# Two attention layers on eight cores: who fills the stacked rows of the first queries and keys

**Trace summary.** How to read it: one execution, slowest core, us unless ns; L and a number is a source line. 1 busy time by engine, 2 the same in 40 slices (tenths; PEclk the granted TensorE clock), 3 DMA queues, 4 the chain that set the end, 5 groups by cost and what they waited for, 6 DMA issues and landing times.

```text
span 655.0 us, 7606 instructions; the slowest of 8 cores (645.0 to 655.0 us)
## 1 busy us (share of the span) xinstructions
PE 607.5 (93%) x2447; PEld 424.1 (65%) x2447; DVE 489.7 (75%) x778; ACT 514.0 (78%) x1081; POOL 449.3 (69%) x318
## 2 busy tenths in 40 slices
PE   6998889999989999998999999999988999797996
PEld 3556667777767767775777776777665566464552
DVE  1997788887877778677788787487567887797544
ACT  1687888999889998879989978867678787476471
POOL 2900788876457877776878855766778899699381
PEclk7996899999999999999999999999979999899798
DMA  8900000000000000000000000000000000000001
GB/s 233 317 14 0 1 1 2 1 2 1 0 2 0 1 2 1 0 2 0 3 0 1 1 1 0 2 1 1 1 1 0 1 1 1 33 2 16 17 16 48
DMA packets 4999, 11.78 MB, mean 18 GB/s; under 512 B 800, under 2 KB 1120, under 8 KB 4448
## 3 DMA queue, kind: packets, MB, share of 16 engines
q1 hardware_dynamic: 4960, 11.31, 5.4%
HBM read 9.21 MB, written 2.10 MB: 17 GB/s over the span
## 4 chain that ended last, share of the span: by engine, by line
PE 67%; DVE 19%; ACT 8%; issue 4%; DMA 2%; SPq 0%; ACTq 0%
PE mx L487 11%; DVE negmax L924 8%; PE st L515 8%; PE acc_own L535 7%; PE acc_own L536 7%; PE acc_own L537 7%; PE acc L550 4%; PE acc L551 4%; ACT mx L759 3%; PE acc L627 3%; PE acc L628 2%; DVE p_hi L954 2%; DVE nm_cols L938 2%; PE acc L624 2%; ACT e_t L793 2%
## 5 line engine op out<-in xcount | busy, mean ns | idle before, releaser
L429 POOL TENSOR_TENSOR p_lo<-e_t,p_hi 128x512 fp32r<-128x512 f32 x227 | 290.4, 1295 | 153.0 <-DVE p_hi L954 76.2
L924 DVE TENSOR_REDUCE negmax<-mx 128x1 f32<-128x512 f32 x368 | 249.2, 686 | 102.6 <-PE mx L487 101.1
L759 ACT ACTIVATE mx<-mx,negmax 128x512 f32<-128x512 f32 x240 | 159.8, 666 | 46.7 <-DVE negmax L924 43.6
L793 ACT ACTIVATE e_t<-st 128x512 f32<-128x512 f32 x256 | 153.6, 601 | 21.6 <-PE st L515 20.6
L487 PE MATMUL mx<-k_stack,q_stack 96*128 96x512 f32 x368 | 153.5, 426 | 14.6 <-ACT mx L759 12.7
L435 POOL TENSOR_TENSOR p_lo<-e,p_hi 128x1024 fp32r<-128x1024 f32 x51 | 120.9, 2400 | 25.0 <-ACT p_hi L830 15.1
L487 PEld LDWEIGHTS mx<-k_stack,q_stack 96*128 96x128 f32 x368 | 70.6, 192 | 59.2 <-ACT mx L759 33.1
L954 DVE TENSOR_REDUCE p_hi<-e_t 128x512 fp32r<-128x512 f32 x159 | 107.2, 675 | 2.0 <-ACT e_t L793 2.0
L515 PE MATMUL st<-q_stack,k_stack 98*128 98x512 f32 x256 | 105.1, 412 | 3.4 <-ACT e_t L793 2.9
L535 PE MATMUL acc_own<-p_hi,xt_hi 128*128 128x512 f32 x256 | 106.2, 415 | 1.0 <-DVE y L977 1.0
L536 PE MATMUL acc_own<-p_hi,xt_lo 128*128 128x512 f32 x256 | 101.5, 397 | 0.0
(11 more groups left out here) (130 smaller groups left out, 727.3 us busy)
## 6 DMA issues: line engine op xcount, KB each, us to landing
xt_raw<-in_xt SPq DMA_DIRECT2D x4, 1024.0 KB, 14.6
x_own<-in_x SPq DMA_DIRECT2D x4, 512.0 KB, 12.7
x_oth<-in_x SPq DMA_DIRECT2D x4, 512.0 KB, 15.9
out<-y SPq DMA_DIRECT2D x8, 256.0 KB, 2.4
w_vn_sb<-in_w_vn SPq DMA_DIRECT2D x1, 256.0 KB, 5.1
w_v_sb<-in_w_v SPq DMA_DIRECT2D x1, 256.0 KB, 10.9
w_all_sb<-in_w_all SPq DMA_DIRECT2D x1, 128.0 KB, 2.3
w_fgh_sb<-in_w_fgh SPq DMA_DIRECT2D x1, 96.0 KB, 7.2
```

The costliest lines, as they stand in the source:

```text
L429: eng.tensor_tensor(p_lo[:, t % RING, :], e_t[:, t % RING, :], p_hi[:, t % RING, :].bitcast(F32), ALU.subtract).then_inc(lo_ok["pool"], 1)
L759: eng.activation(row_bank(k), row_bank(k), ACT.Exp, bias=negmax[:, kind, s, c:c + 1], accum_out=lpart[:, kind, s, c:c + 1]).then_inc(rowsu ...
L793: eng.activation(e_t[:, t % RING, :], st[:, t % 2, :], ACT.Exp).then_inc(exp_ok, 1)
L924: eng.tensor_reduce(negmax[:, maxima_of(unit), s, c:c + 1], row_bank(k), AX.X, ALU.max, negate=True)\
```

**Starting point.**

- time, median of 3 (lowest to highest): 657.06 us (656.81 to 657.41)
- the profiled execution: its time, its span on the slowest core: 656.81 us, 655.0 us
- spans of the eight cores: 645.0 to 655.0 us
- mean granted TensorE clock of the cores: 0.965 to 0.977
- busy over the span: TensorE, VectorE, ScalarE, GpSimd: 93%, 75%, 78%, 69%
- busy from 20 to 50 us, of 30: TensorE, VectorE, ScalarE, GpSimd: 26.98, 29.19, 22.61, 12.45 us
- chain that ended last: TensorE, VectorE, ScalarE: 67%, 19%, 8%

**Computes.**

```python
x: (4, 256, 64, 64)                      # N = 4096 pixels, 256 channels, D = 32
# layer 0
q = einsum('dc,bcn->bdn', q_weight, xf); k = einsum('dc,bcn->bdn', k_weight, xf)
v = einsum('oc,bcn->bon', v_weight, xf)
attn = softmax(einsum('bdi,bdj->bij', q, k), axis=-1)
x = gamma[0] * einsum('bcj,bij->bci', v, attn) + x
# layer 1: f, g, h are projections of x to 32 rows with biases
attn = softmax(einsum('bcq,bck->bqk', f, g), axis=-1)
x0 = einsum('bck,bqk->bcq', h, attn)
x = gamma1[0] * (einsum('bcn,oc->bon', x0, wv) + bv[:, None]) + x
```

**Modification.** The weights are stacked as (k, k, q, g, h) instead of (q, k, g, h). For a block of the core's own half of the pixels (n < NOWN) the projection uses the columns k, k, q, so that the keys come out twice; for a block of the other half it uses k, q, g, h. For own blocks one eviction of ScalarE fills both high rows of the keys. For other blocks GpSimd copies the keys' high rows, and for all blocks it copies the queries' high rows. VectorE makes only the two low parts. The transposed x is loaded after all of x, and GpSimd begins its splits at the sixth block.

```diff
-        w_all_sb = sb("w_all_sb", [P, CT, 4 * D])
+        w_all_sb = sb("w_all_sb", [P, CT, 5 * D])
...
             for i in range(1, NBLK):
                 load_x(ARRIVAL[i])
-                if i in (2, 4, 6):
-                    load_xt(i // 2 - 1)
+            for i in range(3):
+                load_xt(i)
...
-            for i in range(XT_FIRST):
+            def copy_qk(i):
+
+                cut = at(ARRIVAL[i])
+                eng.wait_ge(qk_hi, 2 * i + 2)
+                if ARRIVAL[i] >= NOWN:
+                    eng.tensor_copy(ks[D:2 * D, cut], ks[0:D, cut].bitcast(F32)).then_inc(k_copied, 1)
+                    eng.wait_ge(k_copied, sum(n >= NOWN for n in ARRIVAL[:i + 1]))
+                eng.tensor_copy(qs[2 * D:3 * D, cut], qs[0:D, cut].bitcast(F32)).then_inc(q_copied, 1)
+                eng.wait_ge(q_copied, i + 1)
+
+            for i in range(NBLK):
+                if i > NBLK - 3:
+                    eng.wait_ge(xt_ok, i - NBLK + 3)
+                copy_qk(i)
+                if i >= NBLK - 3:
+                    split_xt(i - NBLK + 3)
+            for i in range(3, XT_FIRST):
                 split_xt(i)
...
             def project_qk(i):
                 n = ARRIVAL[i]
-                rows = (2 if n < NOWN else 4) * D
+                cols = slice(0, 3 * D) if n < NOWN else slice(D, 5 * D)
+                rows = cols.stop - cols.start
                 eng.wait_ge(x_in[n], 16)
                 if i >= 2:
-                    eng.wait_ge(qk_lo, 4 * (i - 1))
+                    eng.wait_ge(qk_lo, 2 * (i - 1))
                 for k in range(CT):
-                    mm = eng.matmul(st[0:rows, i % 2, :], w_all_sb[:, k, 0:rows], x_of(n)[:, k, :],
+                    mm = eng.matmul(st[0:rows, i % 2, :], w_all_sb[:, k, cols], x_of(n)[:, k, :],
                                     start=(k == 0), stop=(k == CT - 1))
...
             for i in range(NBLK):
-                eng.wait_ge(qk_lo, 4 * (i + 1))
+                eng.wait_ge(qk_lo, 2 * (i + 1))
+                eng.wait_ge(q_copied, i + 1)
+                if ARRIVAL[i] >= NOWN:
+                    eng.wait_ge(k_copied, sum(n >= NOWN for n in ARRIVAL[:i + 1]))
...
             def stack_hi(i):
...
-                for r, to in enumerate((qs, ks)):
-                    eng.activation(to[0:D, at(n)], st[r * D:(r + 1) * D, i % 2, :], ACT.Copy).then_inc(qk_hi, 1)
+                eng.activation(ks[0:k_rows, at(n)], st[0:k_rows, i % 2, :], ACT.Copy).then_inc(qk_hi, 1)
+                eng.activation(qs[0:D, at(n)], st[q_from:q_from + D, i % 2, :], ACT.Copy).then_inc(qk_hi, 1)
...
             def stack_lo(i):
                 n = ARRIVAL[i]
-                cut = at(n)
-                for r, (to, lo, copy) in enumerate(((qs, 1, 2), (ks, 2, 1))):
-                    eng.wait_ge(qk_hi, 2 * i + r + 1)
-                    eng.tensor_tensor(to[lo * D:(lo + 1) * D, cut], st[r * D:(r + 1) * D, i % 2, :],
-                                      to[0:D, cut].bitcast(F32), ALU.subtract).then_inc(qk_lo, 1)
-                    eng.tensor_copy(to[copy * D:(copy + 1) * D, cut], to[0:D, cut].bitcast(F32)).then_inc(qk_lo, 1)
+                cut, q_from = at(n), 2 * D if n < NOWN else D
+                eng.wait_ge(qk_hi, 2 * i + 1)
+                eng.tensor_tensor(ks[2 * D:3 * D, cut], st[0:D, i % 2, :], ks[0:D, cut].bitcast(F32),
+                                  ALU.subtract).then_inc(qk_lo, 1)
+                eng.wait_ge(qk_hi, 2 * i + 2)
+                eng.tensor_tensor(qs[D:2 * D, cut], st[q_from:q_from + D, i % 2, :], qs[0:D, cut].bitcast(F32),
+                                  ALU.subtract).then_inc(qk_lo, 1)
```

More of the change, by code:

```diff
@@ L324, in build @@
         qk_psum, qk_hi, qk_lo = sem("qk_psum"), sem("qk_hi"), sem("qk_lo")
+        q_copied, k_copied = sem("q_copied"), sem("k_copied")
         u_psum, u_hi, u_ok = sem("u_psum"), sem("u_hi"), sem("u_ok")
@@ L742, in stack_hi @@
                 eng.wait_ge(qk_psum, i + 1)
+                q_from, k_rows = (2 * D, 2 * D) if n < NOWN else (D, D)
                 if n >= NOWN:
                     eng.activation(gh0[:, at(n - NOWN)], st[2 * D:4 * D, i % 2, :], ACT.Copy)
-                for r, to in enumerate((qs, ks)):
-                    eng.activation(to[0:D, at(n)], st[r * D:(r + 1) * D, i % 2, :], ACT.Copy).then_inc(qk_hi, 1)
+                eng.activation(ks[0:k_rows, at(n)], st[0:k_rows, i % 2, :], ACT.Copy).then_inc(qk_hi, 1)
+                eng.activation(qs[0:D, at(n)], st[q_from:q_from + D, i % 2, :], ACT.Copy).then_inc(qk_hi, 1)
             def split_u(m):
@@ L1130 @@
     shared = {
-        "w_all": by_channel(L0_conv_q_weight, L0_conv_k_weight, L1_conv_wg, L1_conv_wh),
+        "w_all": by_channel(L0_conv_k_weight, L0_conv_k_weight, L0_conv_q_weight, L1_conv_wg, L1_conv_wh),
         "w_fgh": by_channel(L1_conv_wf, L1_conv_wg, L1_conv_wh),
```

**Predicted.** The prediction took VectorE to bound the opening and TensorE to bind next. Four passes saving 1.6 us and the opening's end saving 2.3 sum to 3.9 us, giving 653.2 us, range 650.6 to 656.6.

**Effect.** The kernel now needs 1.5% less time.

| | before | after |
|---|---|---|
| time, median | 657.14 us | 647.55 us |
| the profiled execution: its time, its span on the slowest core | 656.81, 655.0 us | 646.63, 644.8 us |
| spans of the eight cores | 645.0 to 655.0 us | 638.7 to 644.8 us |
| mean of the cores' spans, profiled execution | 650.6 us | 643.5 us |
| transpose of the first maxima starts, mean of the cores | 58.4 us | 51.3 us |

The ratio is 0.9848, 95% interval 0.9831 to 0.9864: the kernel is 1.5% faster, about 9.6 us by the medians, where 3.9 us were forecast. Times are medians over all executions; ratios, and the spans and clocks further down, leave out the few in which the cores of one die ran slower (after the change one of four, 694.15 us, without which the median is 647.21 us; with the twelve copies on VectorE and with two matmuls more also one of four each, and two of thirteen of the kernel before).

What follows compares the result with a forecast made beforehand.

Steps and rivals of the forecast that it cites:

- VectorE binds the opening: Opening, up to the transpose of the first maxima at 60.62 us: VectorE sets the pace; its copies cost 10.4 us over eight blocks.
- one or two copies a pass cost GpSimd less than 2 us: Opening passes: GpSimd's one or two 32x512 copies take below 2 us a pass, and it stands idle otherwise.
- TensorE binds next, at 5.4 us a pass: Opening passes after the change: TensorE sets the pace at 5.4 us, read from the pass from 38.97 to 44.38 us.
- 1.6 was forecast: Four opening passes from 21.17 to 44.38 us: 23.2 us become 21.6 at 5.4 us each, saving 1.6 us.
- ScalarE needs about 4.5 us a pass: Opening passes: ScalarE needs about 4.5 us for four exponentials and two or three evictions.
- the end of the opening, behind these four passes, gains 2.3 us: End of the opening, 44.38 to 60.62 us: 16.2 us become 13.9, saving 2.3 us.
- the second pass begins as before, near 21.2 us: Start of the opening: what lands first does not change, so the second pass still begins near 21.2 us.
- the main loop kept all of it: Main loop behind the opening: it is TensorE's and should keep all of the 3.9 us gained.
- a rival, a lower level of the clock that begins ten microseconds earlier and costs the gain: Clock, from 50 to 60 us: earlier lower level loses 4 to 5 us, time about 658 us; chance of slower 0.08.

**Why the change brought more than twice what was forecast.**

The main cause of the measured outcome: before the change VectorE set the pace of the opening (the passes over the blocks up to the transpose of the first maxima), and the change takes its copies away. A VectorE pass before was 5.3 to 6.1 us while GpSimd split pieces of x beside it. Alone it was 4.84 us at best: four maxima in 2.5 us, two subtractions at 0.68, two copies at 0.42; in every second pass 0.76 us for a product's split come on top. After the change VectorE has 3.9 or 4.7 us, 4.3 on the mean, and TensorE and ScalarE set the passes at 4.46.

The runs bear this out. With the twelve copies that GpSimd makes put back on VectorE, all else as after the change, the kernel took 653.2 us and not 647.6, and the opening ended 2.7 us later. With only the loads and splits moved late, and all sixteen copies still on VectorE, the opening ended 3.0 us earlier than before, but the kernel took 656.9 us against 657.2 before. With the copies on GpSimd but loads and splits early as before it took 648.0 us, and with the keys projected once 647.8: those parts of the change bring nothing measurable on top. Late splits shorten the opening only while VectorE still has copies that GpSimd can slow: by 3.0 us with the copies there, by 0.4 without.

Point by point:

- The prediction said that VectorE binds the opening: right. Its lines were 82% of the stretch from 20 to 36 us in the chain of waits on core 1.
- It said that one or two copies a pass cost GpSimd less than 2 us: right. A copy took 0.61 us, and on no core did TensorE wait for one from 14 to 41 us.
- It said that TensorE binds next, at 5.4 us a pass: the engine was half right, the price wrong, and this is the step that failed. The 5.4 us were read from the pass that began at 38.97 us before the change, taken for TensorE's own because hardly a wait stood in its rows. It was still a pass of VectorE, which was busy 9.69 of the 10 us from 40 to 50 us and makes the whole chain of waits in that pass (slowest core of the kernel before, 38.97 to 44.38 us):

```profile
by line: DVE negmax L924 67.9%; DVE k_stack L908 12.7%; DVE q_stack L908 12.6%; DVE q_stack L910 7.7%; DVE k_stack L910 7.7%; issue 2.9%
```

TensorE's rows there only looked full, since the ends of matmuls are modelled. The starts tell it. Here are a projection, the first score tiles and the projection for layer 1 in that pass, and then in a pass after the change (start us, duration us):

```profile
38.97 1.93 PE L455 MATMUL st<-x_own,w_all_sb 128*64 128x512 f32 x4
40.83 0.73 PE L487 MATMUL mx<-k_stack,q_stack 96*128 96x512 f32 x2
...
42.64 1.90 PE L469 MATMUL acc_own<-w_u,x_own 128*128 128x64 f32 x16
```

```profile
23.03 1.91 PE L473 MATMUL st<-x_own,w_all_sb 128*96 128x512 f32 x4
24.38 1.03 PE L505 MATMUL mx<-k_stack,q_stack 96*128 96x512 f32 x2
...
25.71 1.90 PE L487 MATMUL acc_own<-w_u,x_own 128*128 128x64 f32 x16
```

From the projection to the layer-1 projection 3.67 us passed before and 2.68 after, for the same number of matmuls; that is the whole difference between 5.41 and 4.41 us. Laid end to end, in the run with two matmuls more a pass and without these two, TensorE's pass is 4.4 us (1.72 projection, 0.95 four score tiles, 1.73 the projection for layer 1). After the change four passes took 17.8 us on the mean of the cores, 22.6 before: 4.8 us gained where 1.6 was forecast.
- It said that ScalarE needs about 4.5 us a pass: right, and so it stands level with TensorE. One eviction of 0.59 us more on ScalarE in each of six projections let the opening end 3.3 us later; two matmuls, 0.52 us, more on TensorE in each of them let it end 2.2 us later.
- It said that the end of the opening, behind these four passes, gains 2.3 us: 1.7 measured on the mean of the cores.
- It said that the second pass begins as before, near 21.2 us: on the mean of the cores it began 0.6 us earlier, at 18.6 and not 19.2. The slowest core of each kernel, 21.17 and 18.60, shows 2.6 us; the forecast was read from the core that began last. That core had a granted clock of 0.83 in its first 20 us, which may be a part of it: after the change a core with 0.83 began 0.9 us behind the mean.
- Sum for the mean core: 0.6 + 4.8 + 1.7 = 7.1 us in the opening, against 3.9. Of the 5.7 us by which the forecast fell short, 3.2 are thus the four passes, 0.6 the start, minus 0.6 the end, and 2.5 lie behind the opening or in how far the slowest core stands from the mean. In the profiled executions the mean span fell by 7.0 us (650.6 to 643.5), so the main loop kept all of it, as forecast.
- The rest, from 7.1 to 9.6 us: over all executions behind the ratio, the mean span fell by 8.8 us (651.9 to 643.1), with 7.4 us less time at the lower level of the clock, and the slowest core stood 2.3 us above the mean and not 3.4. In the two profiled executions alone the lower level's time fell by 3.8 us; the 3.6 us between the two figures are worth 1.8 us at half the speed, by my estimate, which is the size of the 1.7 us between the opening's 7.1 and the 8.8. That is argued from these numbers, not shown by an experiment of its own, and the forecast had no term for either part.
- The prediction named a rival, a lower level of the clock that begins ten microseconds earlier and costs the gain: it began 5.0 us earlier on the mean of the cores (49.4 to 44.4), but it also ended 5.8 us earlier (69.0 to 63.2). The stretch moved along with the work and cost no more than before.

The clock can take most of such a gain back, as the run with nothing but the late loads and splits suggests: the opening ended 3.0 us earlier, the lower level began 3.2 us earlier (46.2 against 49.4) and ended at 70.1 instead of 69.0, the mean span fell by 1.2 us, and the time stayed at 656.9. What decides when the clock rises was not tried.

**What to carry to other kernels.**

Price the next bottleneck from its own instructions laid end to end, not from the shortest pass in sight: a pass without visible waits can still belong to the engine that binds now. When three engines share a pipeline of passes, write down all three sums, before and after the change (VectorE 4.8 to 6.1 us and then 4.3, ScalarE 4.5, TensorE 4.4); the gain is the distance from the first to the second. A gain at the start of a kernel counts in full only if the work behind it is run at the same clock, so compare the granted clock of the stretch behind as well as the moment at which it begins.

**What the runs showed of the hardware.**

Before the change VectorE's copies of 32x512 took 0.42 us with GpSimd idle and mostly 0.7 to 1.35 us beside its splits (0.47 to 1.50 over the eight cores), while VectorE's subtractions out of PSUM (0.68 us) and its maxima (0.68 us) took the same in both. The timeline of core 1 of the kernel before shows one such meeting, VectorE and then GpSimd (start us, duration us):

```profile
22.82 0.69 DVE L908 TENSOR_TENSOR k_stack<-st,k_stack 32x512 fp32r<-32x512 f32 x1
23.54 1.34 DVE L910 CAST k_stack<-k_stack 32x512 fp32r<-32x512 f32 x1
```

```profile
23.34 1.26 POOL L407 TENSOR_TENSOR xt_lo<-xt_raw,xt_hi 128x512 fp32r<-128x512 f32 x1
24.55 0.80 POOL L405 CAST xt_hi<-xt_raw 128x512 fp32r<-128x512 f32 x1
```

The copy was issued at 23.54, GpSimd's subtraction ended at 24.60, and the copy at 24.88, as if it had sat the other out. The Trainium skill, "SBUF — State Buffer", section "Who interferes with whom", says that copies and casts of VectorE can take a pair of ports that GpSimd also uses, whole and for the length of an instruction, and that reductions never do; this trace agrees, with 1.34 us for the copy and 0.68 for the maxima.

The same copy costs GpSimd 0.61 us, against 0.42 us of an undisturbed VectorE, so 1.4 times as much. The Trainium skill, "GPSIMD Engine Reference", section "4.1 Engine selection", gives elementwise work to VectorE but calls GpSimd roughly at line rate with one input. The trace agrees in part, with a copy that VectorE makes faster and GpSimd not much slower; in this kernel it was still worth moving, since GpSimd had the time and VectorE had not.

The lower level of TensorE's clock, after the change from 43.4 to 63.9 us on core 1, came right where the last passes made TensorE wait for ScalarE (waits of 0.2 to 0.5 us before 41.6, 42.8 and 43.5 us), after 30 us without a gap. A stretch at 1.2 GHz stood in this place in every kernel profiled here, 17 to 24 us long on the mean of the cores (10 to 27 us on single ones).
